# Cross-attention scores in a decoder layer: from 128-row block-diagonal products to 64x64 tiles, two sequences a step, with the turns written out

### What does this kernel compute?

```python
def _ln(z, g, b):
    m = jnp.mean(z, axis=-1, keepdims=True)
    v = jnp.mean(jnp.square(z - m), axis=-1, keepdims=True)
    return (z - m) * jax.lax.rsqrt(v + EPS) * g + b
...
# RWKV block: x (64, 64, 128); WKV recurrence over the 64 tokens of each sequence
rwkv = sr * _wkv(time_decay, time_first, k, v)
x = x + jnp.einsum('btd,cd->btc', rwkv, att_ow)
...
kk = jnp.square(jax.nn.relu(jnp.einsum('btc,fc->btf', xk, f_kw)))
kv = jnp.einsum('btf,cf->btc', kk, f_vw)
x = x + jax.nn.sigmoid(jnp.einsum('btc,dc->btd', xr, f_rw)) * kv
...
# cross attention, H = 16 heads of DH = 8; k and v are the context
wq = (q @ wq_w.T + wq_b).reshape(b, t, H, DH)
wk = (k @ wk_w.T + wk_b).reshape(b, t, H, DH)
wv = (v @ wv_w.T + wv_b).reshape(b, t, H, DH)
scores = jnp.einsum('bthd,bshd->bhts', wq, wk) / jnp.sqrt(jnp.float32(DH))
probs = jax.nn.softmax(scores, axis=-1)
attn = jnp.einsum('bhts,bshd->bthd', probs, wv)
return attn.reshape(b, t, d) @ wo_w.T + wo_b
...
# gated FFN with whole-tensor quantisation of its activations
x = act_qdq(x)
up = act_qdq(x @ lpbq_dequant(w_up).T)
gate = act_qdq(x @ lpbq_dequant(w_gate).T)
...
x = _layernorm(x + rwkv_block(x)); x = _layernorm(x + cross_attention(x, ctx)); x = _layernorm(x + ffn(x))
```

### What does the change do?

The heads are put in two row groups: heads 0 to 7 on partitions 0 to 63, heads 8 to 15 on 64 to 127. `Kbd` and `Qbd` have 8 blocks instead of 16, and each score product takes 64 partitions of them. `scores` handles two sequences a step, with eight matmuls of 64x64 weights and 256 columns for them and the same sixteen selector products, and fills both banks; `probabilities` reads both banks with one activation of 1024 elements. The order of TensorE's and ScalarE's steps in a turn is another, and the loops over turns are written out for all engines.

```diff
--- before.py
+++ after.py
@@ -270,8 +270,10 @@
             assert top[0] <= 2 * IT * tokens
             return a if dt == F32 else a.bitcast(dt)
 
-        Qbd = carve(H * N).rearrange("p (h t) -> p h t", h=H)
-        Kbd = carve(H * N // 2, BF16).rearrange("p (h t) -> p h t", h=H)
+        HR = H // 2
+        ROWS = [slice(0, P // 2), slice(P // 2, P)]
+        Qbd = carve(HR * N).rearrange("p (h t) -> p h t", h=HR)
+        Kbd = carve(HR * N // 2, BF16).rearrange("p (h t) -> p h t", h=HR)
         probs = carve(NSEQ * N).rearrange("p (b n) -> p b n", b=NSEQ)
         VW = 32 * NPAIR
         Vbd = carve(NSEQ * VW).rearrange("p (b n) -> p b n", b=NSEQ)
@@ -406,8 +408,8 @@
             first_turn()
             turn(2, 1, None, 3)
             between()
-            with engine.Fori(3, CH) as n:
-                turn(n, engine.snap(n - 1), engine.snap(n - 2), engine.snap(n + 1))
+            for n in range(3, CH):
+                turn(n, n - 1, n - 2, n + 1)
             turn(CH, CH - 1, CH - 2, None)
             turn(None, CH, CH - 1, None)
             before_last()
@@ -444,18 +446,18 @@
                 after_last(sp, s.sa_psum, n, 8)
                 sp.wait_ge(s.k_bf, n)
                 for h in range(H):
-                    sp.dma_start(Kbd[DH * h:DH * (h + 1), h, :], k_bf[DH * h:DH * (h + 1), :]).then_inc(s.kbd_in, 16)
+                    sp.dma_start(Kbd[DH * h:DH * (h + 1), h % HR, :], k_bf[DH * h:DH * (h + 1), :]).then_inc(s.kbd_in, 16)
                 if at is not None:
                     sp.wait_ge(s.ctxT_psum, n)
                     load(at, ctx_tok, ctx_d, s.ctx_in)
-                after_last(sp, s.st_psum, n, 8)
+                after_last(sp, s.st_psum, n, 4)
                 sp.wait_ge(s.qT, n)
                 for h in range(H):
-                    sp.dma_start(Qbd[DH * h:DH * (h + 1), h, :], qT[DH * h:DH * (h + 1), :]).then_inc(s.qbd_in, 16)
+                    sp.dma_start(Qbd[DH * h:DH * (h + 1), h % HR, :], qT[DH * h:DH * (h + 1), :]).then_inc(s.qbd_in, 16)
 
             spread(1, N)
-            with sp.Fori(2, CH) as n:
-                spread(n, sp.snap(n * N))
+            for n in range(2, CH):
+                spread(n, n * N)
             spread(CH, None)
 
             def store(n, b):
@@ -627,14 +629,14 @@
                 if u == 0:
                     pe.wait_ge(s.kbd_in, 16 * H * m)
                     pe.wait_ge(s.q_bf, m)
-                    after_last(pe, s.probs, m, 8)
+                    after_last(pe, s.probs, m, 4)
                 if u >= 2:
                     pe.wait_ge(s.nmax, 8 * m + (u - 9))
                 t, half = divmod(u, 2)
                 for q in range(2):
                     seq = 2 * t + q
-                    last = mm(ST[half][T * q:T * (q + 1), :], q_bf[:, T * seq:T * (seq + 1)],
-                              Kbd[:, 8 * half:8 * (half + 1), T * seq:T * (seq + 1)])
+                    last = mm(ST[half][T * q:T * (q + 1), :], q_bf[ROWS[half], T * seq:T * (seq + 1)],
+                              Kbd[ROWS[half], :, T * seq:T * (seq + 1)])
                 last.then_inc(s.sa_psum, 1)
 
             def maxima(m):
@@ -644,29 +646,36 @@
                     last = pe.transpose(DEN.bitcast(BF16)[0:H, P * t:P * (t + 1)], nm[:, t, :], identb[:, :])
                 last.then_inc(s.nmT_psum, 1)
 
-            def scores(m, seq):
-
-                if seq == 0:
+            def scores(m, pair):
+
+                if pair == 0:
                     pe.wait_ge(s.nmax, 8 * m)
                     pe.wait_ge(s.nmT, m)
                     pe.wait_ge(s.kT, m)
                     pe.wait_ge(s.qbd_in, 16 * H * m)
-                if seq >= 2:
-                    pe.wait_ge(s.probs, 8 * m + (seq - 9))
-                bank = ST[seq % 2]
-                for hp in range(2):
-                    mm(bank[T * hp:T * (hp + 1), :], kT[:, T * seq:T * (seq + 1)],
-                       Qbd[:, hp:H:2, T * seq:T * (seq + 1)], True, False)
-                for j in range(NPAIR):
-                    last = mm(bank[:, T * j:T * (j + 1)], selT[:, 2 * j:2 * j + 2, :].rearrange("p a t -> p (a t)"),
-                              nmT[:, T * seq:T * (seq + 1)], False, True)
+                else:
+                    pe.wait_ge(s.probs, 4 * m + (pair - 4))
+                for q in range(2):
+                    now = slice(T * (2 * pair + q), T * (2 * pair + q + 1))
+                    for hp in range(2):
+                        for half in range(2):
+                            mm(ST[half][T * hp:T * (hp + 1), N // 2 * q:N // 2 * (q + 1)], kT[ROWS[half], now],
+                               Qbd[ROWS[half], hp:HR:2, now], q == 0, False)
+                for q in range(2):
+                    now = slice(T * (2 * pair + q), T * (2 * pair + q + 1))
+                    for j in range(NPAIR):
+                        half, jj = divmod(j, NPAIR // 2)
+                        at = N // 2 * q + T * jj
+                        last = mm(ST[half][:, at:at + T], selT[:, 2 * j:2 * j + 2, :].rearrange("p a t -> p (a t)"),
+                                  nmT[:, now], False, True)
                 last.then_inc(s.st_psum, 1)
 
             def values(m, seq):
                 if seq == 0:
                     pe.wait_ge(s.vb_ready, m)
                     after_last(pe, s.oT, m)
-                pe.wait_ge(s.probs, 8 * m + (seq - 7))
+                if seq % 2 == 0:
+                    pe.wait_ge(s.probs, 4 * m + (seq // 2 - 3))
                 for j in range(NPAIR):
                     g = j // 2
                     at = 32 * j + 16 * (1 - j % 2)
@@ -712,21 +721,17 @@
                 run(maxima, m)
                 run(gate2, k)
                 run(scores, m, 0)
+                run(receptance, n)
                 run(scores, m, 1)
+                run(output2, k)
                 run(values, m, 0)
+                run(values, m, 1)
                 run(scores, m, 2)
-                run(receptance, n)
-                run(scores, m, 3)
-                run(output2, k)
-                run(values, m, 1)
-                run(scores, m, 4)
-                run(scores, m, 5)
                 run(values, m, 2)
                 run(values, m, 3)
-                run(scores, m, 6)
-                run(scores, m, 7)
+                run(output1, n)
+                run(scores, m, 3)
                 run(values, m, 4)
-                run(output1, n)
                 run(values, m, 5)
                 run(values, m, 6)
                 run(values, m, 7)
@@ -827,9 +832,10 @@
                 for g in range(FFN_GROUP, len(GROUPS)):
                     weights(g, g + 3)
 
-            def probabilities(m, seq):
-                act.wait_ge(s.st_psum, 8 * m + (seq - 7))
-                f(probs[:, seq, :], ST[seq % 2], ACT.Exp, scale=SCALE).then_inc(s.probs, 1)
+            def probabilities(m, pair):
+                act.wait_ge(s.st_psum, 4 * m + (pair - 3))
+                f(probs[:, 2 * pair:2 * pair + 2, :].rearrange("p q (r x) -> p r q x", r=2),
+                  ps[:, 6:8, :].rearrange("p r (q x) -> p r q x", q=2), ACT.Exp, scale=SCALE).then_inc(s.probs, 1)
 
 
             def h1(n):
@@ -897,7 +903,7 @@
 
             def keep_key(n):
                 act.wait_ge(s.key_next, n)
-                after_last(act, s.st_psum, n, 8)
+                after_last(act, s.st_psum, n, 4)
                 f(kT, key_next, ACT.Identity).then_inc(s.kT, 1)
 
             def context_value(n, half):
@@ -960,20 +966,16 @@
                 run(probabilities, m, 0)
                 run(new_weight, n)
                 run(past_decay, n)
+                run(new_share, n)
                 run(probabilities, m, 1)
-                run(new_share, n)
-                run(probabilities, m, 2)
                 run(past_share, n)
-                run(probabilities, m, 3)
                 run(sigmoid2, k)
                 run(gate1, n)
                 run(reciprocal1, n)
-                run(probabilities, m, 4)
+                run(probabilities, m, 2)
                 run(ln0, following)
-                run(probabilities, m, 5)
-                run(probabilities, m, 6)
                 run(ln2, k)
-                run(probabilities, m, 7)
+                run(probabilities, m, 3)
                 run(reciprocal3, m)
                 run(context_value, k, 0)
                 run(ln1, n)
```

### Where does the old version spend its time?

How to read it: one execution, slowest core, us unless ns; L and a number is a source line. 1 busy time by engine, 2 the same in 40 slices (tenths; PEclk the granted TensorE clock), 3 DMA queues, 4 the chain that set the end, 5 groups by cost and what they waited for, 6 DMA issues and landing times.

```text
span 624.4 us, 9966 instructions
## 1 busy us (share of the span) xinstructions
PE 415.3 (67%) x3407; PEld 223.1 (36%) x3407; DVE 416.8 (67%) x793; ACT 300.9 (48%) x468; POOL 220.9 (35%) x429
## 2 busy tenths in 40 slices
PE   0428489979969969969969969967499500000672
PEld 0225435525525524524624625523244200000662
DVE  7778848578578578577686662241456899279573
ACT  1235356526537536536535535523358953391450
POOL 6344542632631631541541440200101540180287
PEclk9957699979979989989989979979599955555797
DMA  5300001000000000000000000000000000000022
GB/s 147 114 1 5 22 17 28 1 17 25 0 17 25 0 17 16 9 17 8 17 17 8 20 19 9 3 16 2 0 1 0 0 0 0 1 0 0 1 62 74
DMA packets 16952, 11.49 MB, mean 18 GB/s; under 512 B 2575, under 2 KB 14878, under 8 KB 16926
## 3 DMA queue, kind: packets, MB, share of 16 engines
q1 hardware_dynamic: 16926, 11.16, 7.1%
HBM read 5.91 MB, written 2.10 MB: 13 GB/s over the span
## 4 chain that ended last, share of the span: by engine, by line
PE 48%; DVE 19%; issue 11%; ACT 8%; POOL 7%; SPq 3%; DMA 2%; DVEq 1%; POOLq 0%; ACTq 0%
PE ps L474 47%; ACT arena L793 4%; DVE mx L1574 4%; DVE x_all L1317 3%; DMA x_all<-in_x 2%; DVE arena L1588 2%; DVE arena L1602 2%; SPq L454 2%; POOL n2t L1109 1%; POOL x_tok L1109 1%; POOL arena L1210 1%; ACT x3T_all L793 1%; ACT qT L793 1%; DVE lnst L1295 1%; DVE nm L1464 1%
## 5 line engine op out<-in xcount | busy, mean ns | idle before, releaser
L793 ACT ACTIVATE arena<-ps 128x512 f32<-128x512 f32 (+4 forms) x161 | 101.6, 632 | 140.2 <-PE ps L474 129.4
L474 PE MATMUL ps<-x3T_all,wT 128*128 128x512 f32 (+1 forms) x160 | 91.5, 706 | 8.1 <-DVE x3T_all L1570 4.2
L474 PE MATMUL ps<-wT,mixed 128*128 128x128 f32 x96 | 13.5, 305 | 90.5 <-DVE mixed L1614 90.5
L474 PE MATMUL ps<-arena,kT 128*64 128x512 f32 x256 | 70.3, 628 | 1.3 <-DMA arena<-qT 1.3
L793 ACT ACTIVATE arena<-arena,magic_c,qi 128x1536 f32<-128x1536 f32 (+1 forms) x32 | 51.5, 1657 | 33.3 <-DVE qi L1552 17.4
L1574 DVE TENSOR_REDUCE mx<-arena 128x1 f32<-128x1536 f32 (+1 forms) x32 | 55.4, 1746 | 9.8 <-ACT arena L793 9.8
L1464 DVE TENSOR_REDUCE nm<-ps 128x8 bf16<-128x512 f32 x64 | 42.1, 686 | 28.3 <-PE ps L474 28.2
L474 PEld LDWEIGHTS ps<-x3T_all,wT 128*128 128x128 f32 x160 | 31.6, 216 | 44.9 <-issue 30.6
L1123 POOL TENSOR_TENSOR trio<-arena 128x512 f32<-128x512 f32 x8 | 14.7, 1834 | 90.1 <-DVE arena L1352 90.1
L474 PEld LDWEIGHTS ps<-wT,mixed 128*128 128x128 f32 x96 | 12.8, 217 | 91.8 <-DVE mixed L1614 90.9
L474 PE MATMUL ps<-arena,q_bf 128*64 128x512 bf16 x128 | 27.5, 452 | 26.8 <-DVE nm L1464 25.5
(11 more groups left out here) (160 smaller groups left out, 897.4 us busy)
## 6 DMA issues: line engine op xcount, KB each, us to landing
ctx_tok<-in_ctx SPq DMA_DIRECT2D x8, 256.0 KB, 2.9
arena<-k_bf SPq DMA_DIRECT2D x128, 8.0 KB
arena<-qT SPq DMA_DIRECT2D x128, 16.0 KB
out_dram<-x_tok SPq DMA_DIRECT2D x4, 256.0 KB, 2.3
out_dram<-n2t SPq DMA_DIRECT2D x4, 256.0 KB, 2.3
x_all<-in_x SPq DMA_DIRECT2D x1, 256.0 KB, 2.8
arena<-in_L_attn_f_kw SPq DMA_DIRECT2D x1, 256.0 KB, 2.8
arena<-in_L_attn_f_vw SPq DMA_DIRECT2D x1, 256.0 KB, 3.0
```

Of the source, the lines that this page charges most:

```text
L474: return pe.matmul(o, lhsT, rhs, start=start, stop=stop, skip_group_check=True)
L793: return nc.scalar.activation(o, i, func, bias=bias, scale=scale)
```

### What were the times without the change?

| what | value |
|---|---|
| median of 3 runs | 621.72 us (621.0 to 622.85) |
| profiled execution: span (no other time of its own is on record) | 624.4 us |
| TensorE busy | 415.3 us, 67% |
| VectorE busy | 416.8 us, 67% |
| ScalarE busy | 300.9 us, 48% |
| mean granted clock of TensorE | 0.847 |
| shares of the chain that ended last | PE 48%, DVE 19%, issue 11%, ACT 8%, POOL 7% |
| TensorE busy from 162 to 206 us | 37.83 of 44 us |
| VectorE busy from 162 to 206 us | 32.10 of 44 us |

### What was expected?

A steady 47.7 us turn was taken as about 33 us of gapless TensorE, then some 15 us of ScalarE, GpSimd and VectorE chain. Sum: 621.7 - 5.5 - 2.5 - 5 = 608.7; predicted 608.5 us, 600 to 617 in 8 of 10.

### What happened to the run time?

Run time went up by 1.2%.

The changed kernel takes 630.5 us (625.12 to 636.12, 4 runs) against 621.36 us before. The ratio is 1.0115, with a 95% interval of 1.0068 to 1.0162. In a second comparison, on the chip of the experiments, it took 630.99 us against 621.23 us, ratio 1.0165 (1.0073 to 1.0257). So it is slower by a little over one per cent, where 2% faster had been forecast. The longest run of each comparison (636.12 and 636.84 us) was at a lower clock than the rest and is left out of the ratios.

The account below looks back on a forecast made before the run.

Parts of the forecast that it names:

- Smaller score products: TensorE's score matmuls as 64x64 tiles, four at once, stream half as long: 8 x 0.5 = 4.0 us less a turn.
- The rival of row groups one after the other: Score tiles in different row groups run serially: 8 us more a turn, about 670 us; slower in all 0.09.
- Waits I expect: ... 0.8 at the output product ... 3.1 back: New TensorE waits a turn: 0.3 second pair, 1.5 third exponential, 0.8 output product, 0.5 last exponential; 0.9 us net gain.
- The clock: TensorE's clock falling after the new waits: no term in the sum, named only for an end near 630 us.
- the rival in which new waits and the clock cost 7 us a turn: Row groups overlap, but waits and the falling TensorE clock cost 7 us a turn: near 630 us; slower in all 0.09.
- the 5 and 2.5 us that the forecast took off elsewhere: Gains outside the six turns: 5 us from written-out loops, 2.5 us in the turn without the recurrence.
- Unrolling ... 5 us for five turns: Written-out turns drop register and address work between GpSimd's last rr and first maximum: about 0.8 us a turn, 5 in all.
- The turn without the recurrence gains 2.5: The one turn without an RWKV chunk was to become 2.5 us shorter.
- 0.9 less: Net gain in each of six turns, cheaper scores less 3.1 us of new waits: 0.9 us, 5.5 in all.

### Why was the prediction wrong?

The main cause of the outcome is the place of the RWKV output product in TensorE's order. The change moved it ahead of the last score step, in front of a VectorE result that was not ready. In the profiled execution TensorE then stood idle for 3.1 to 3.4 us in each of six turns, ran the product at half clock (2.05 us instead of 1.16) and the scores behind it slower (1.57 to 1.73 instead of 1.09). With that one step put back behind the last scores and the fifth value step, the changed kernel took 608.4 us instead of 631.0, and 2.3% less than the kernel before. With that one step moved in the kernel before, and nothing else, that kernel took 638.3 us instead of 621.8.

- Smaller score products: the prediction said 4.0 us a turn less of TensorE, if the row groups ran side by side. Right: a pair of sequences streams in 1.03 us, where one took 1.01, and with the selector products a turn has 4.4 us less. The rival of row groups one after the other did not occur.
- "Waits I expect: ... 0.8 at the output product ... 3.1 back": this step failed. The wait was seen in the right place and mis-sized: it measured 3.39 us. The sum listed a wait of 1.5 us for the third exponential ahead of it, which would bring TensorE late to the product. But in the changed order the first step that needs this exponential is the fourth score step, and that stands behind the product. It can't delay the product, and while TensorE waited for VectorE it was done (203.3 to 204.3 us). TensorE was at the product at 202.9, 12.0 us after the gate product that opens this stretch. That is 3.1 us sooner than the kernel before came to the same place, behind the fourth value step. VectorE's result had moved forward by only 1.7 us, from 17.0 to 15.3 us after the gate product (206.2 us, where the forecast had 208.6). Of the waits for exponentials there were 0.17 and 0.49 us a turn. With the product put back behind the scores, the wait of 1.4 us for the third exponential was there. All waits came to 4.1 us instead of 3.1.
- The clock: the sum put the slower work behind the wait at nothing, which is the second step that failed. It is 1.4 us a turn in the profiled execution. The text had it only in the rival in which new waits and the clock cost 7 us a turn and the time ends near 630 us. That is where the time came out, and the rival had the mechanism right, but the number is partly luck: the cost was 5.5 us a turn, and the 5 and 2.5 us that the forecast took off elsewhere were not there, but for 0.3 us. With the gap filled by matmuls whose result nobody reads, so that the product ran in 1.13 us, the kernel took 622.2 us instead of 631.0, although the VectorE result came no earlier (15.3 us after the gate product in both). So about 9 of the 22.6 us that the misplaced step costs go with the idle time's effect on the clock, and the rest with the wait itself and the work pushed behind it. The filler needs time of its own and moved some of the slow clock into the maxima, so this split is rough.
- "Unrolling ... 5 us for five turns": wrong. The kernel before with its turns written out and nothing else changed took 623.3 us against 621.2, ratio 0.9997 (0.9955 to 1.0038). The 0.8 us read from two turns was not the registers but the other work of the turn: in written code too, VectorE's normalisations take 3.97 us in a turn with an RWKV chunk and 3.23 us in one without. What slows them there was not tried.
- "The turn without the recurrence gains 2.5": it gained 0.3 us (39.66 us from reduction to reduction instead of 39.92). From the scores to the sums it did gain 2.1 us, with three waits for exponentials of 2.1 us in all. But its maxima ran longer at the lower clock: 10.5 us at a mean granted clock of 0.53, against 8.6 us at 0.69 before. This differs between executions: the same steps took 38.0 us in the trace of the kernel with the filled gap, and 38.6 us where the product was put back.
- The sum again with what the traces show: 621.7 us, and 1.1 us more from the gate product to the sums (23.0 instead of 21.9) in six turns instead of 0.9 less, nothing for the written-out turns, 0.3 less for the turn without the recurrence. That is 628 us, where 630.5 was measured. And that the kernel with the product put back took 608.4 us, almost the 608.5 of the forecast, is luck: the forecast got there with 5 us for written-out turns that are worth nothing.
- Open: the profiled executions of the changed kernel, 625.1 and 624.7 us, were its shortest, and the others took 630 to 632. An execution of 633 us of the kernel with loops on all engines but TensorE, which has the same gap, shows the half clock held for longer behind the gap and in the maxima, with turns of 47.9 to 50.8 us. And where the product was put back, turns of one execution took 43.8 to 46.6 us, the longer ones with a longer stretch of half clock in the maxima. That the same happens in the changed kernel's own longer executions is likely, and not shown. The price of the single pair of banks alone was not measured in a run; it shows as waits of 1.4 + 0.2 us a turn where the product was put back, and of 2.1 us in the turn without the recurrence.

### What carries over to other kernels?

When work is taken off the busiest engine, go through its order again and ask at each wait when the other engine's result comes. An engine that is faster reaches a fixed result earlier and stands before it, and all that is queued behind stands too; here the gain of a cheaper stage was kept only with steps that were ready placed ahead of the one that waited. Before a difference between a looped and a written turn is put down to the loop, compare two turns of the same kind with the same work in them.

### What did the runs show of the hardware?

Matmuls in all four 64x64 tiles, fp32 with 256 columns, run side by side: 16 records in 1.03 us, against 4 records of 128x64 with 512 columns in 1.01 us.

A gap of 3.1 to 3.4 us on TensorE was followed by the half clock at once in all six turns of the changed kernel's first trace, and in five of six of its second and of the kernel with loops; in the one left the product behind the gap still took 1.84 and 1.26 us, and the scores 1.99. A gap of 1.9 us was followed by the half clock in three of six turns, after a further product of 1.1 to 1.2 us had run at or near full speed, and in the others (1.7 to 1.9 us) not at all. In the kernel with the product put back the wait of 1.43 us for the exponential was followed by steps at full speed in all six turns (1.03 and 1.16 us). How long the half clock then lasted differed between executions and turns: in the maxima 5.7 us in one turn of the changed kernel, 13.2 us in a turn of the kernel with the filled gap, although TensorE was busy for 13.11 of these 13.20 us. Useless matmuls that kept TensorE busy made a kernel faster, 622.2 us against 631.0.
